# Layer-0 score weights spread once into a kept PSUM bank, and a ring of seven banks

## What was changed

One of the eight banks is taken out of the ring and holds the spread weights for the whole run; they are made once, ahead of graph 0. The other 15 calls of `wa0_rows` go, `dot_x` reads the kept bank and signals `s_ready`, and `s_row` waits for that in place of the freed bank. The ring has seven banks. The order of all other units on all engines stays.

```diff
-        ring = Ring(banks, [sem(f"bank_full{i}") for i in range(8)], [sem(f"bank_free{i}") for i in range(8)])
+        wa0_bank = banks.pop()
+        ring = Ring(banks, [sem(f"bank_full{i}") for i in range(7)], [sem(f"bank_free{i}") for i in range(7)])
...
-            def wa0_rows(g):
-                if not live(g):
-                    return
-                if g == 0:
-                    pe.wait_ge(pool_consts, POOL_CONSTS)
-                    pe.wait_ge(wa0_ready, 2 * KF)
-                spread(take("wa0", g), [wa0[:, t, k:k + 1] for t in range(2) for k in range(KF)])
+            def wa0_rows():
+                pe.wait_ge(pool_consts, POOL_CONSTS)
+                pe.wait_ge(wa0_ready, 2 * KF)
+                for i in range(2 * KF):
+                    last = nc.tensor.transpose(wa0_bank[:, i * P:(i + 1) * P],
+                                               wa0[:, i // KF, i % KF:i % KF + 1].broadcast_to([P, P]), ident[:])
+                last.then_inc(wa0_spread, 1)
...
             def s_row(g):
-                ring.emptied(pe, "wa0", g)
+                pe.wait_ge(s_ready, nth(1, g, 0))
...
             def opening():
-                wa0_rows(0)
+                wa0_rows()
...
-                wa0_rows(1)
...
             def step(t):
...
                 a_row(t - 4, 2)
-                wa0_rows(t - 1)
                 xl2_block(t - 5, 0)
...
             def dot_x(g):
                 dve.wait_ge(x_in, nth(16, g, 15))
-                u = ring.full_for(dve, "wa0", g)
+                if g == 0:
+                    dve.wait_ge(wa0_spread, 1)
                 for k in range(2):
                     for b in range(NB):
...
-                last.then_inc(u.free, 1)
+                last.then_inc(s_ready, 1)
```

More of the change, by code:

```diff
@@ L150, in build @@
                                                            sem("rden0_ready"), sem("xs_ready"))
+        wa0_spread, s_ready = sem("wa0_spread"), sem("s_ready")
         mix0_ready, stats_ready, moments_ready = sem("mix0_ready"), sem("stats_ready"), sem("moments_ready")
@@ L367, in opening @@
                 mask_rows(2, 1)
-                wa0_rows(2)
                 gather0(1, 0)
@@ L383, in opening @@
                 xl1_half(0, 3, 1)
-                wa0_rows(3)
                 b_row(0, 0)
@@ L442, in opening @@
                 a_row(0, LAST)
-                wa0_rows(4)
                 gather0(3, 1)
@@ L540, in closing @@
                 a_row(12, 2)
-                wa0_rows(15)
                 c_row(12, 0)
@@ L1505, in dot_x @@
                         place = attn0[g % 2][:, b, k * F:(k + 1) * F]
-                        last = nc.vector.tensor_tensor_reduce(place, u.bank[:, k * F:(k + 1) * F], x_t[g % 2][:, b, :],
+                        last = nc.vector.tensor_tensor_reduce(place, wa0_bank[:, k * F:(k + 1) * F], x_t[g % 2][:, b, :],
                                                               1.0, 0.0, ALU.mult, ALU.add, s[g % 2][:, k, b:b + 1])
-                last.then_inc(u.free, 1)
+                last.then_inc(s_ready, 1)
             def make_mask(g):
```

## The program it belongs to

```python
Wh = jnp.matmul(h, W)
s_i = Wh @ a[:F_out, 0]
s_j = Wh @ a[F_out:, 0]
e = _leaky(s_i[:, :, None] + s_j[:, None, :])
e = jnp.where(adj > 0, e, -9e15)
attention = jax.nn.softmax(e, axis=1)
h_prime = _leaky(jnp.einsum('bij,bjf->bif', attention, Wh))
x1 = _layernorm(x + h_prime)
```

## The kernel as it stood

| | |
|---|---|
| median of 3 runs | 975.26 us |
| profiled execution: time, span | 975.32 us, 973.6 us |
| PE busy | 923.7 us (95%) |
| PE weight load busy | 790.2 us (81%) |
| DVE busy | 807.8 us (83%) |
| ACT busy | 738.8 us (76%) |
| GpSimd (POOL) busy | 424.4 us (44%) |
| granted TensorE clock, mean | 0.989 |

### Its profile

The page is one execution under the profiler, slowest core; times in us unless marked ns, Lnnn a source line. Parts: engine busy times, 40 slices in busy tenths (PEclk is TensorE's granted clock), DMA queues, the critical chain, the costliest instruction groups (busy, mean ns, idle before and its releaser), DMA issues.

```text
span 973.6 us, 16706 instructions
## 1 busy us (share of the span) xinstructions
PE 923.7 (95%) x5824; PEld 790.2 (81%) x5824; DVE 807.8 (83%) x2200; ACT 738.8 (76%) x1441; POOL 424.4 (44%) x319
## 2 busy tenths in 40 slices
PE   2699999999999999999999999999999999999984
PEld 1367879798898979889797988989798887989873
DVE  5768887988989799898979989897998878697953
ACT  3558977978797887869788786978878787687842
POOL 1008380836346172633617263371725528082821
PEclk9999999999999999999999999999999999999996
DMA  7220001020110202011020201102020000000001
GB/s 243 101 73 1 23 32 35 1 86 2 45 44 14 74 1 79 9 44 44 9 80 1 73 16 44 44 5 84 1 66 23 1 23 1 23 1 23 2 22 44
DMA packets 28676, 37.38 MB, mean 38 GB/s; under 512 B 944, under 2 KB 20016, under 8 KB 28592
## 3 DMA queue, kind: packets, MB, share of 16 engines
q1 hardware_dynamic: 28592, 36.31, 11.4%
HBM read 27.92 MB, written 8.39 MB: 37 GB/s over the span
## 4 chain that ended last, share of the span: by engine, by line
PE 88%; DVE 5%; issue 3%; ACT 2%; DMA 1%; POOL 0%; SPq 0%; POOLq 0%; ACTq 0%; DVEq 0%
PE bank L313 23%; PE bank L235 12%; PE bank L276 11%; PE bank L198 11%; PE bank L349 11%; PE bank L338 10%; PE bank L249 6%; PE bank L325 3%; DVE junk L1621 2%; PE bank L218 1%; PE bank L260 1%; DMA x_t<-in_x_dram 1%; ACT attn L1045 1%; ACT xs L1054 1%; DVE logit L1633 0%
## 5 line engine op out<-in xcount | busy, mean ns | idle before, releaser
L828 POOL TENSOR_TENSOR logit<-logit,mask 128x1024 f32<-128x1024 f32 x160 | 340.7, 2145 | 132.9 <-ACT logit L1091 132.9
L313 PEld LDWEIGHTS bank<-xl,logit 128*128 128x128 f32 x2048 | 244.9, 192 | 11.4 <-issue 5.1
L313 PE MATMUL bank<-xl,logit 128*128 128x129 f32 x2048 | 249.5, 275 | 1.5 <-ACT logit L1111 1.1
L1091 ACT ACTIVATE logit<-bank,xl 128x512 f32<-128x512 f32 x320 | 198.1, 700 | 43.1 <-PE bank L198 43.1
L1621 DVE CUSTOM_DVE_ANT_0 junk<-bank,mask_T 128x512 bf16<-128x512 f32 x320 | 200.9, 683 | 2.9 <-PE bank L198 2.5
L1633 DVE TENSOR_TENSOR logit<-logit,bank 128x1024 f32<-128x1024 f32 x160 | 191.5, 1209 | 10.1 <-PE bank L198 8.8
L235 PE MATMUL bank<-attn,xs 128*128 128x512 f32 x256 | 119.5, 611 | 14.9 <-ACT xs L1054 14.5
L276 PE MATMUL bank<-w_t,x1T 128*128 128x258 f32 (+1 forms) x512 | 133.6, 386 | 0.0
L349 PE MATMUL bank<-xl,logit 128*128 128x257 f32 x512 | 124.2, 387 | 4.5 <-ACT logit L1111 4.5
L338 PE MATMUL bank<-w_t,hid_T 128*128 128x259 f32 x512 | 122.1, 382 | 0.2 <-DVE hid_T L1655 0.2
L349 PEld LDWEIGHTS bank<-xl,logit 128*128 128x128 f32 x512 | 96.0, 195 | 17.1 <-ACT logit L1111 4.8
(11 more groups left out here) (80 smaller groups left out, 1253.0 us busy)
## 6 DMA issues: line engine op xcount, KB each, us to landing
adj_t<-in_adj_dram SPq DMA_DIRECT2D x16, 1024.0 KB, 5.1
x_t<-in_x_dram SPq DMA_DIRECT2D x16, 512.0 KB, 3.8
out_dram<-out_t SPq DMA_DIRECT2D x16, 512.0 KB, 2.9
w_t<-in_L_gnn_W_dram SPq DMA_DIRECT2D x3, 256.0 KB, 6.2
w_t<-in_L_gnn_W_dram SPq DMA_DIRECT2D x1, 512.0 KB, 5.9
hid_T<-in_L_gnn_a_dram SPq DMA_DIRECT2D x1, 256.0 KB, 5.8
hid_T<-in_L_gnn_att_src_dram SPq DMA_DIRECT2D x1, 256.0 KB, 6.3
hid_T<-in_L_gnn_att_dst_dram SPq DMA_DIRECT2D x1, 256.0 KB, 6.4
```

The lines of the kernel that those rows point to most:

```text
L313: last = nc.tensor.matmul(u.bank[:, j * D1:(j + 1) * D1], logit[n][:, k, q * P:(q + 1) * P], xl1[g % 2][:, k, n * D1:(n + 1) * D1], start= ...
L828: nc.gpsimd.tensor_tensor(logit[n][:, b, :], logit[n][:, b, :], mask[g % 4][:, b, :], ALU.add).then_inc(masked_ready[layer], 1)
L1091: last = nc.scalar.activation(logit[n][:, b, :], u.bank[:], ACT.Prelu, bias=a_col(g, n, b), alpha=SLOPE)
```

## On the chip

Change in run time: +4.3%.

The changed kernel takes 1017.05 us (median of 4 runs, 1016.67 to 1018.09) against 975.36 us: 41.7 us slower, ratio 1.0434 (95% interval 1.0422 to 1.0447). The forecast was 996 us with 1002 as its upper end: the direction was right, the size missed by half.

What follows compares the result with a forecast made beforehand. The prediction took PE to set the pace in the ten steps. From 975.3 us it added 19 for the steps (waits less saved transposes) and 1.7 for opening and closing: 996 us, range 987 to 1002.

Steps and rivals of the forecast that it cites:

- In the steps PE alone sets the pace, so a transpose is worth its full time and a wait costs its full time: Ten steps: PE busy for all of 200 us, DVE for 178; one `wa0_rows` less saves 0.44 us a step.
- Two units come too early, together with the spread 1.9 us a step, 19 us in ten: Each step: second gather0 waits 0.72 us, second half of head 1 waits 1.63, less 0.44 for the spread.
- the second wait: Each step: second half of head 1 waits 1.63 us for the gather0 bank, which DVE copies out until 542.14.
- all other units keep about 1 us or more: Each step: apart from the two early units, every unit's bank is free about 1 us or more ahead.
- Opening and closing have the same kind of waits and the same savings; I put them at +1 to +2 us together: Outside the ten steps: waits for younger banks and saved transposes, together 1 to 2 us slower.
- The rivals: Whole kernel: loss from kept bank, new signal or missing transposes, or DVE too full to move; no chance given.
- DVE catches up within the step: Ten steps: both waits close to nothing, only transposes count, about 969 us; faster by over 0.2% had chance 0.06.

## Afterwards

### Why the forecast was right in direction and wrong in size

**The main cause.** The change costs 41.7 us (975.4 to 1017.05) because one bank of eight left the ring through which PE hands its results on, and PE had to wait for consumers that still read the bank seven units back. With the ring cut to seven and nothing else changed, the kernel took 1021.6 us, 46.8 more than before. The missing transposes give a part back: the changed kernel is 4.6 us faster than that one, less than the 6.6 us that 15 spreads of 0.44 us last, as in the opening nothing was gained by them. With three of four transposes dropped for 11 graphs from the steps on, and all else as before, 3.3 us were saved, 0.3 less than their length.

**"In the steps PE alone sets the pace, so a transpose is worth its full time and a wait costs its full time": right.** In the kernel before PE was busy for all of the 56.95 us of a step. Dropping three transposes of 0.11 us took a step to 56.62 us, and moving one DVE copy ahead of the mask of the next graph, which removed one wait, took the changed kernel's step from 58.93 to 58.02 us, and the whole to 1007.3 us.

**"Two units come too early, together with the spread 1.9 us a step, 19 us in ten": right in the sum, 1.98 us a step by the period (58.93 against 56.95), but partly by errors that cancel.** The units are the second gather (the second half of a graph's product of layer-0 attention weights and x) and the second half of head 1 in layer 1. The second gather came 0.94 us later where 0.72 was forecast: the forecast took its start from the chain of waits, 529.97, and the timeline has it at 529.80. For the same reason the second wait should have read 1.8 us, not 1.63. It was worth 0.91, the time by which a step got shorter when the copy went ahead of the mask: in the changed kernel the mask ahead of the copy took 1.82 us, not 2.87, and the forecast took that duration over as fixed. And a third unit waited 0.52 us, the first half of head 2. The forecast held that all other units keep about 1 us or more; that was wrong for two, the spread of the scores (s_row) and this one. In the kernel before the bank that this one now needs was emptied 0.4 us after its start (the spread of the scores' one too, but the waits of PE ahead of it cover that), and the delay of PE ahead of it gives no help, since ScalarE's work on that bank hangs behind PE's own mask transposes and moves with them.

**"Opening and closing have the same kind of waits and the same savings; I put them at +1 to +2 us together": this step failed.** They cost 20.9 us, as much as the ten steps together (20.7): 5.6 in the opening and 15.3 in the closing. One step had been counted unit by unit, the 160 us ahead of the steps and the 240 behind them not at all. Their order is another one, with closer partners: in the kernel before, the second gather of graph 14 started at 762.5 us, and the bank now seven places back, that of a spread of head 3's score terms (b_row), was emptied at 765.3; PE's idle time there in the changed kernel is 2.66 us. With the kept bank given back to the ring once graph 15's scores were done, the kernel took 1004.8 us, 12.3 less, and lost nothing from there on. The same count over the whole trace of the kernel before gives 57 us of lateness, 15.9 of it in the closing, where 15.3 came, and 7.6 in the opening, where 4.1 came of the banks. The savings failed in the opening as well: with the spread of graph 3 gone PE only waited 1.78 us in place of 1.35 for VectorE, the clock fell behind that wait, and the opening lost 1.3 us with it.

**Two things move the sum besides the count.** One is POOL. The mask is a DVE operation with one SBUF operand; it takes 1.2 us with no POOL operation beside it; in most of the ten steps it takes 1.8 us beside one begun earlier that ends 0.75 us after its start (changed kernel), and 2.9 beside one that ends 1.8 us after (before). In the changed kernel DVE reaches it later against POOL, so it costs 1.05 us less per step, and that took the second wait from 1.8 to 0.8 or 0.9 us. By the Trainium skill, "SBUF — State Buffer", section "Who interferes with whom", a tensor_scalar of DVE can run in a mode that needs the pair of SBUF ports it shares with GpSimd; the pair is an exclusive lock, and the instruction that is issued later blocks; the trace agrees: the mask ends about 1.1 us behind the end of POOL's operation in both kernels. The other is the clock: behind the 2.90 us wait PE's granted clock stood at 0.50 and then 0.68, and the gather took 5.16 us, not 3.70; that adds about 1.5 us to the closing. In the opening the granted clock was lower (0.58 at 45 to 50 us and 0.81 at 70 to 75, where the kernel before has 0.85 and 1.00), and ahead of the first late bank the changed kernel was 1.9 us behind, 1.3 of it at 72 to 79 us, where the kernel before had the full clock. The Trainium skill, "TensorE: Matmul & The Clock Gate", Part 1, says that the throttled state is the default and activity releases it; the rows agree: 0.50 at 848 to 850 us, behind PE's wait, and 1.00 again at 852 to 854, with PE busy throughout.

**The rivals fell.** In the steps neither the kept bank nor the new signal costs anything: the kernel with seven banks that still makes the spreads for every graph, and has neither kept bank nor signal, has the same three groups of waits, 7.8, 6.9 and 6.0 us, and a step of 59.37 us, which is 58.93 and one spread of 0.44. "DVE catches up within the step", the forecast's way to 969 us, fell with the same rows: each chain starts at a point where DVE already waits for PE. That the missing transposes cost time holds for the opening alone: of its 5.6 us, 4.1 are waits for younger banks (4.1 also with seven banks and the spreads left in), a spread gone gives 0.44 back, and about 1.9 go with the lower clock. That part is read from one trace of each kernel; the fall of the clock at 72 to 74 us stands in all four traces of kernels without the spreads and in none of the three with them, and no run tried it by itself.

**Why not keep the weights elsewhere.** With them in SBUF and the ring whole, the kernel took 1055.7 us: the product of two SBUF operands waited for POOL and took up to 4.6 us, not 0.41, PE waited for VectorE behind it, and the clock fell in those waits (mean 0.958, not 0.989). The Trainium skill says in the same section of "SBUF — State Buffer" that a DVE instruction with two SBUF inputs contends with a GpSimd instruction that reads SBUF; the trace agrees, with 2.34 us for a product that began 0.26 us into a POOL operation of 2.32 us.

### What to carry to other kernels

A ring of buffers that several consumers empty is a list of deadlines. Before taking a buffer out, count for every unit of the whole run, opening and closing too, when the buffer n-1 places back was emptied in the trace; sum what is negative; and ask of each whether its chain begins behind the producer, since then it moves with the producer and the wait stays. A permanent tenant of a bank saves its making (0.44 us a graph here) and pays with a place in the ring for the whole run (46.8 us here); give the place back as soon as the tenant's last reader is done, and look at the order of the one consumer that each wait names before touching anything larger.

### What the runs showed of the hardware that was not expected

- A DVE product of 128x256 f32 took 0.41 us with one input in PSUM, whatever POOL did (128 calls, at most 0.425), and up to 4.57 us with both inputs in SBUF.
- An int32-to-bf16 tensor_scalar of 128x2048, one SBUF input, took 1.2 us alone and 2.87 us when a POOL operation begun earlier ran on for 1.8 us.
- PE's clock fell to 0.50 during a wait of 2.90 us and during one of 4.62 us. Behind the same wait of 2.66 us, at the second gather of graph 14, the gather ran at full speed (3.70 us) in two kernels and at the lower clock (5.40 us) in two others, the ring of seven with the spreads and the one with the copy ahead of the mask: the length of the wait alone does not tell.
- With a spread of 0.44 us gone from just ahead of a wait, PE waited 1.78 us in place of 1.35; the clock fell soon behind it, in all four traces without that spread and in none of the three with it, and four transposes then took 1.06 us, not 0.60.
